# The second attention's queries projected with features on partitions, their RMS factor moved to the normaliser, and the k and v projections reordered

## The diff under test

q is no longer made tile by tile. `queries_of(e)` makes a chunk of 128 features for all 512 tokens: the weight slice is the stationary operand, the transposed tokens are the moving one. The result already lies as `qrT` wants it, so `qs`, its scaling and the 16 transposes of `transpose_q` go. ACT applies weight and ReLU straight from PSUM and also squares the chunk. DVE sums the squares over the chunks, turns them in blocks of 32 and reduces them to the mean square of each token; ACT takes the root; DVE writes rms times 1e-6 into `den_eps`, which takes the place of the constant in line 1212.

The projections then run as k0, v0, both remaining `transpose_x1`, k1, v1, the four chunks of q, k2, k3, v2, v3, in other banks. The sum for `kv` runs over tiles outside and chunks inside, waiting for k and v of one tile at a time. All four `linear` stand ahead of `transpose_heads(0)`. The split of v's weight stands ahead of that of q's.

```diff
-W2_ORDER = ("out", "q", "v")
+W2_ORDER = ("out", "v", "q")
-W2_LOW_ORDER = ("q", "v", "out")
+W2_LOW_ORDER = ("v", "q", "out")
@@ scalar
-                act.activation(qs[:, t, :], bank[:, KQV_BANKS[(3 * t + 1) % 6], :], ACT.Copy,
-                               scale=rrms[:, t, 1:2]).then_inc(qs_ready, 1)
+            def queries(c):
+
+                act.wait_ge(q2_psum, c + 1)
+                act.activation(qrT[:, c, :], bank[:, QT_BANKS[c], :], ACT.Relu, scale=col("qn", c)).then_inc(qrT_ready, 1)
+                act.activation(squares[:, c, :], bank[:, QT_BANKS[c], :], ACT.Square).then_inc(squares_ready, 1)
+
+            square_of(0)
+            keep_v(0)
+            high_xT(2 * TT + 2, X1_BANKS)
+            high_xT(2 * TT + 3, X1_BANKS)
+            square_of(1)
+            keep_v(1)
+            for c in range(C):
+                queries(c)
+            square_of(2)
+            act.wait_ge(sum_step, C + P // QB + 2)
+            act.activation(rms_q, mean_sq, ACT.Sqrt).then_inc(rmsq_ready, 1)
+            square_of(3)
+            keep_v(2)
+            keep_v(3)
@@ vector
+            for c in range(1, C):
+                add_squares(c)
+            dve.wait_ge(sum_step, C - 1)
+            dve.transpose(flipped_sq[:], squares[:, 0, :]).then_inc(sum_step, 1)
+            dve.wait_ge(sum_step, C)
+            dve.reduce_sum(parts_sq[:, 0, :], flipped_sq[:].rearrange("p (b k) -> p b k", k=QB), AX.X).then_inc(sum_step, 1)
...
-                dve.tensor_scalar(norm[:, t].rearrange("p (b g) h -> p b g h", b=2), la[:, :, :, P:VW], DEN_EPS, None,
+                dve.tensor_scalar(norm[:, t].rearrange("p (b g) h -> p b g h", b=2), la[:, :, :, P:VW], den_eps[:, t:t + 1], None,
@@ tensor
-            def transpose_q(t):
-                pe.wait_ge(qs_ready, t + 1)
-
-                wait(pe, qrT_ready, t - 1)
-                for c in range(C):
-                    ins = pe.transpose(bank[:, QT_BANKS[t % 2], c * P:(c + 1) * P], qs[:, t, c * P:(c + 1) * P], ident[:])
-                ins.then_inc(qsT_psum, 1)
+            def queries_of(e):
+                pe.wait_ge(w2_ready, 2 * 2)
+                pe.wait_ge(xl_ready, 3 * TT)
+                if e == 2:
+                    pe.wait_ge(kw_ready, 1)
+                if e == 3:
+                    pe.wait_ge(v_ready, 1)
+                project(QT_BANKS[e], [cut(w2["q"], c, e * P, (e + 1) * P) for c in range(C)],
+                        [cut(xT, c, 0, T) for c in range(C)]).then_inc(q2_psum, 1)
+
+            keys_of(0)
+            values_of(0)
+            transpose_x1(2)
+            transpose_x1(3)
+            keys_of(1)
+            values_of(1)
+            for e in range(C):
+                queries_of(e)
+            keys_of(2)
+            keys_of(3)
+            values_of(2)
+            values_of(3)
+
+            pe.wait_ge(pads_ready, 1)
+            pe.wait_ge(squares_ready, C)
+            for t in range(TT):
+                pe.wait_ge(k_ready, t + 1)
+                pe.wait_ge(v_ready, t + 1)
                 for c in range(C):
-                for t in range(TT):
                     ins = pe.matmul(bank[:, KV_BANKS[c], 0:VW], ks[:, t, c * P:(c + 1) * P], vs[:, t, c, :],
                                     start=(t == 0), stop=(t == TT - 1))
...
-            for t in range(TT - 1):
+            for t in range(TT):
                 linear(t)
...
             transpose_heads(0)
-            linear(TT - 1)
             transpose_heads(1)
```

More of the change, by code:

```diff
@@ L178, in perceiver_block @@
         square = at(48, "square", [P, D])
-        qs = at(64, "qs", [P, TT, D])
+        heads = at(64, "heads", [P, TT, D])
+        squares = at(64, "squares", [P, C, T])
+        flipped_sq = at(50, "flipped_sq", [P, T])
         ks = at(72, "ks", [P, TT, D])
@@ L331, in perceiver_block @@
         rrms_ready = sem("rrms_ready")
-        qs_ready = sem("qs_ready")
+        squares_ready = sem("squares_ready")
+        sum_step = sem("sum_step")
+        rmsq_ready = sem("rmsq_ready")
         kw_ready = sem("kw_ready")
@@ L776, in _ @@
             for h in range(2):
+                high_w2("v", h)
+            for h in range(2):
                 high_w2("q", h)
-            for h in range(2):
-                high_w2("v", h)
             for t in range(TT):
@@ L786, in _ @@
                     high_xT(2 * TT + 1, X1_BANKS)
[L788 to L801, removed]
@@ L824, in _, with square_of, keep_v @@
-            queries(TT - 1)
+            act.wait_ge(w2_ready, 2)
+            def square_of(t):
+                act.wait_ge(k2_psum, t + 1)
+                wait(act, k_ssq, t)
+                act.activation(square[:], bank[:, K_BANKS[t], :], ACT.Square,
+                               accum_out=ssq[:, t:t + 1]).then_inc(k_ssq, 1)
+                act.wait_ge(ms_ready, t + 1)
+                act.activation(rms[:, t:t + 1], rms[:, t:t + 1], ACT.Sqrt).then_inc(rms_ready, 1)
+            def keep_v(t):
+                act.wait_ge(v2_psum, t + 1)
+                act.copy(vs[:, t, :, 0:P], bank[:, V_BANKS[t], :].rearrange("p (c k) -> p c k", c=C)).then_inc(v_ready, 1)
@@ new lines, in _ @@
+            dve.wait_ge(sum_step, C + 1)
+            for g in range(1, P // QB):
+                dve.tensor_copy(parts_sq[0:QB, g, :], parts_sq[g * QB:(g + 1) * QB, 0, :]).then_inc(sum_step, 1)
+            dve.wait_ge(sum_step, C + P // QB)
+            dve.reduce_sum(mean_sq, parts_sq[0:QB].rearrange("p g b -> p b g"), AX.X).then_inc(sum_step, 1)
+            dve.wait_ge(sum_step, C + P // QB + 1)
+            dve.tensor_scalar(mean_sq, mean_sq, 1.0 / D, RMS_EPS, ALU.mult, ALU.add).then_inc(sum_step, 1)
@@ L1203, in _ @@
+            scale_k(2)
+            relu_k(2)
+            dve.wait_ge(rmsq_ready, 1)
+            for g in range(P // QB):
+                dve.tensor_scalar(den_eps[g * QB:(g + 1) * QB, :], rms_q.rearrange("p (t g) -> p g t", g=P // QB)[:, g, :],
+                                  DEN_EPS, None, ALU.mult).then_inc(sum_step, 1)
+            scale_k(3)
+            relu_k(3)
+            dve.wait_ge(sum_step, C + P // QB + 2 + P // QB)
             dve.wait_ge(masks_ready, MASKS)
@@ L1584, in _, with keys_of @@
[L1584 to L1591, removed]
+            pe.wait_ge(k2_ready, 2)
+            def keys_of(t):
+                pe.wait_ge(xl_ready, 2 * TT + t + 1)
+                if t < 2:
+                    pe.wait_ge(x1_ready, 2 * t + 1)
+                if t == 2:
+                    pe.wait_ge(kw_ready, 2)
+                if t == 3:
+                    pe.wait_ge(v_ready, 2)
+                project(K_BANKS[t], [cut(xT, c, t * P, (t + 1) * P) for c in range(C)],
+                        [cut(w2["k"], c, 0, D) for c in range(C)]).then_inc(k2_psum, 1)
@@ new lines, in values_of @@
+            def values_of(t):
+                pe.wait_ge(w2_ready, 2)
+                if t < 2:
+                    pe.wait_ge(x1_ready, 2 * t + 2)
+                else:
+                    pe.wait_ge(xl_ready, 2 * TT + t + 1)
+                project(V_BANKS[t], [cut(xT, c, t * P, (t + 1) * P) for c in range(C)],
+                        [cut(w2["v"], c, 0, D) for c in range(C)]).then_inc(v2_psum, 1)
+            def queries_of(e):
[7 more added lines that the diff above has]
+                        [cut(xT, c, 0, T) for c in range(C)]).then_inc(q2_psum, 1)
```

100 lines of the change are left out of this document (35 added, 65 removed).

## The program it belongs to

```python
qkv = x @ W_qkv                       # x is the layer-normed [512, 512]
q, k, v = jnp.split(qkv, 3, axis=-1)
q = rmsnorm(q, qn_w)                  # w * q * rsqrt(mean(q*q) + 1e-6), the mean over all 512 features
k = rmsnorm(k, kn_w)
q, k, v = map(split_heads, (q, k, v)) # 16 heads of 32
q = relu(q); k = relu(k)
kv = einsum('bhnd,bhne->bhde', k, v)
out = einsum('bhnd,bhde->bhne', q, kv)
normalizer = einsum('bhnd,bhd->bhn', q, k.sum(axis=2)) + 1e-6
out = out / normalizer[..., None]
return out @ W_out + b_out
```

## Where the time went without the edit

| | us |
|---|---|
| median of 3 runs | 538.21 (537.74 to 538.25) |
| the profiled execution | 538.51 |
| its span in the profile | 536.7 |
| PE busy, share of the span | 528.3, 98% |
| DVE busy | 360.8, 67% |
| ACT busy | 249.7, 47% |
| POOL busy | 198.6, 37% |

### Its profile

How to read it: one execution, slowest core, us unless ns; L and a number is a source line. 1 busy time by engine, 2 the same in 40 slices (tenths; PEclk the granted TensorE clock), 3 DMA queues, 4 the chain that set the end, 5 groups by cost and what they waited for, 6 DMA issues and landing times.

```text
span 536.7 us, 6796 instructions
## 1 busy us (share of the span) xinstructions
PE 528.3 (98%) x2450; PEld 439.2 (82%) x2450; DVE 360.8 (67%) x618; ACT 249.7 (47%) x415; POOL 198.6 (37%) x134
## 2 busy tenths in 40 slices
PE   8899999999999999999999999999999999999997
PEld 7788788888888888888888888888888888888886
DVE  5474656876567866566878554999966517538757
ACT  5652343755544544454545354557365452551210
POOL 2629041321311222234144432547359929800000
PEclk9999999999999999999999999999999999999999
DMA  8801323242332224422322221243421304200002
GB/s 286 324 22 56 119 79 110 88 156 79 102 134 78 78 85 151 149 87 79 133 103 79 80 74 45 78 158 117 151 85 34 124 2 152 84 1 0 1 1 78
DMA packets 15152, 51.58 MB, mean 96 GB/s; under 512 B 1808, under 2 KB 2320, under 8 KB 14480
## 3 DMA queue, kind: packets, MB, share of 16 engines
q1 hardware_dynamic: 15120, 51.16, 26.9%
HBM read 50.11 MB, written 1.05 MB: 95 GB/s over the span
## 4 chain that ended last, share of the span: by engine, by line
PE 95%; DVE 2%; DMA 1%; SPq 1%; ACT 1%; issue 0%
PE bank L1372 27%; PE bank L1479 11%; PE bank L1480 11%; PE bank L1478 11%; PE bank L1467 11%; PE bank L1469 10%; PE bank L1468 10%; PE bank L1362 1%; DMA wv_raw<-wv_in 1%; PE bank L1592 1%; PE bank L1601 1%; DVE ct_l L958 0%; DVE xT_l L909 0%; PE bank L1720 0%; PE bank L1554 0%
## 5 line engine op out<-in xcount | busy, mean ns | idle before, releaser
L554 POOL TENSOR_TENSOR cn_l<-raw_n,cn_h 128x1024 fp32r<-128x1024 f32 x32 | 77.7, 2428 | 197.3 <-ACT cn_h L713 197.3
L731 ACT COPY ring<-bank 128x512 f32<-128x512 f32 x64 | 37.7, 589 | 149.7 <-PE bank L1469 149.4
L1467 PE MATMUL bank<-qk_h,ct_h 128*128 128x512 f32 x256 | 99.7, 389 | 1.1 <-DVE top L1028 1.1
L1028 DVE TENSOR_TENSOR top<-top,bank 128x512 f32<-128x512 f32 x60 | 41.2, 686 | 87.4 <-ACT ring L731 86.9
L1469 PE MATMUL bank<-qk_h,ct_l 128*128 128x512 f32 x256 | 99.6, 389 | 0.0
L1468 PE MATMUL bank<-qk_l,ct_h 128*128 128x512 f32 x256 | 99.6, 389 | 0.0
L1478 PE MATMUL bank<-ph,cn_h 128*128 128x512 f32 x256 | 99.6, 389 | 0.0
L1479 PE MATMUL bank<-pl,cn_h 128*128 128x512 f32 x256 | 99.6, 389 | 0.0
L1480 PE MATMUL bank<-ph,cn_l 128*128 128x512 f32 x256 | 99.6, 389 | 0.0
L1467 PEld LDWEIGHTS bank<-qk_h,ct_h 128*128 128x128 f32 x256 | 48.1, 188 | 11.5 <-DVE ct_l L958 1.5
L1468 PEld LDWEIGHTS bank<-qk_l,ct_h 128*128 128x128 f32 x256 | 48.1, 188 | 10.0
(11 more groups left out here) (237 smaller groups left out, 868.3 us busy)
## 6 DMA issues: line engine op xcount, KB each, us to landing
raw_t<-ctx_t SPq DMA_DIRECT2D x32, 512.0 KB, 4.2
raw_n<-ctx_n SPq DMA_DIRECT2D x32, 512.0 KB, 3.3
piece_raw<-pieces SPq DMA_DIRECT2D x12, 512.0 KB, 3.3
xs<-x SPq DMA_DIRECT2D x4, 256.0 KB, 5.2
wq_raw<-wq_t SPq DMA_DIRECT2D x4, 256.0 KB, 6.3
wk_raw<-wk_in SPq DMA_DIRECT2D x1, 1024.0 KB, 7.7
w_k_raw<-wqkv_in SPq DMA_DIRECT2D x1, 1024.0 KB, 7.3
w_out_raw<-wout_in SPq DMA_DIRECT2D x1, 1024.0 KB, 5.4
```

Source lines behind the costliest of these rows:

```text
L554: pool.tensor_tensor(cn[p % CNB][1][:], raw_n[p % 2][:], cn[p % CNB][0][:].bitcast(F32), ALU.subtract).then_inc(cnl_ready, 1)
L1028: dve.tensor_tensor(top[:], top[:], bank[:, S_BANKS[i % 2], :], ALU.max).then_inc(max_done, 1)
L1467: pe.matmul(bank[:, dst, :], ct[i // 2 % 2][0][:, c, keys], qk[0][:, c, :], start=(c == 0), stop=False)
```

## On the chip

About level: a run takes 0.33% less time than it did.

| | before | after |
|---|---|---|
| median of the runs beside each other, us | 538.50 (20 runs, 537.71 to 540.23) | 537.03 (20 runs, 536.55 to 538.47) |
| profiled execution, us | 538.51 | 536.98 |
| its span, us | 536.7 | 535.2 |
| PE records | 2450 | 2434 |

The ratio is 0.9967, with a 95% interval of 0.9960 to 0.9975. By the ratio the kernel is faster by 1.78 us, between 1.35 and 2.15; the medians differ by 1.47. The forecast was 537.3 us and minus 0.95 us. So the time lies in the range, but the gain is larger than the likeliest case said, and it falls in the class "faster by over 0.2%", which had 0.30, and not in "within 0.2%", which had 0.63.

What follows compares the result with a forecast made beforehand. PE was taken to bound the kernel, busy almost without a gap in this stage. Minus 1.86 us (projections), 0 (sum) and plus 0.90 (`linear(3)`) gave minus 0.96, so 537.3 us from 538.21; range 536.3 to 538.0.

Steps and rivals of the forecast that it cites:

- likeliest case: Whole kernel: minus 0.96 us from the stage, about 537.3 us; chance 0.70.
- Part 1: Projections on PE: q's 16 transposes go, so the sum for `kv` starts 1.86 us earlier.
- Part 2: Sum for `kv`: 0 us change, its inputs ready in time, v3 2.0 us and k3 3.0 us early.
- The last add: DVE's final add of q's squares over the chunks, priced at 0.98 us.
- The small steps behind it: DVE's block transpose and first reduction, bounded by 0.98 us each, then five small steps, bounded by 0.30 us.
- some 4 to 5 us: q's new arithmetic beside 48 matmuls of k and v: its cost on the path if that cover were gone.
- Part 3: `linear(3)` moved ahead of the head transposes: plus 0.90 us, about 1.0 us of idle PE before `w_out`.
- the lag: First mask product, about 0.5 us behind its matmuls: could cost up to 0.25 us before `linear(0)`, taken as 0.
- a mask product that `linear(0)` waits for: Between the sum for `kv` and `linear`: listed as a sign that the prediction was wrong.
- the full gain: Rival: no gap opens before `w_out` and all 1.86 us is kept, 536.35 us; chance 0.12.
- The clock did not fall in the new gap: Rival: clock falls to 1.2 GHz before `w_out`, plus 2.72 us, 540.0 us; gain gone from 4 slow matmuls; chance 0.04.
- DVE and ACT were not late: Rival: late inputs make PE wait before the sum's last four matmuls; 540.25 us if 5 us late; chance 0.04.

Runs made afterwards that it cites:

- three-add kernel: Kernel after with three more adds of `squares` on DVE between the queries' mean square and the scaling of k2: 536.94 us, ratio 0.9975.
- eight-add kernel: Kernel after with eight more adds of `squares` on DVE between the queries' mean square and the scaling of k2: 546.47 us, ratio 1.0138.
- both experiments on `linear`: `linear(3)` back between the head transposes in the kernel after: 536.25 us, ratio 0.9952; all four `linear` ahead in the kernel before: 539.08 us, ratio 1.0012.
- with GpSimd held back: Kernel after with eight more DVE adds of `squares`, and GpSimd waiting until the last `linear` is done: 539.27 us, ratio 1.0018.

## Afterwards

### Why the prediction was right and where it was wrong

*Part 1.* Minus 1.86 was forecast and minus 1.88 measured; PE is busy all the way from k0 into the sum, as the pieces rebuilt from starts said. What the prediction did not price is that this rests on the new order of the sum. It put that order at 0, which holds as a cost; the old order would have taken 0.99 us of the gain.

*Part 2.* k3 is 3.8 us early (3.0 at least was forecast), v3 2.1 (2.0). ACT's two new operations took 0.69 and 0.59 us, as priced. The last add was not: it took 1.71 us and was priced at 0.98, from an add of an earlier stage. The small steps behind it stayed under their bounds, so their sum held. The three-add kernel shows the cover, the eight-add kernel its end. That "some 4 to 5 us" would be on the path without the cover no run tests. What the prediction did not see is that a late DVE holds up the copy of v2 as well as k3, and that it runs into GpSimd's splits: with these the wait is 7.5 us and not 2.0.

*Part 3.* The wait of about 1.0 us ahead of `w_out` came at 1.05 to 1.1, and both experiments on `linear` put its cause where the prediction did. `linear` took 0.14 us more, within the bounds of 0 to 0.25 for the lag, and the sum's 0.09 the other way pays for most of it. The prediction's list of signs had a mask product that `linear(0)` waits for under wrong; it came, but small.

*The step that failed* is the last one of the sum: "The profiled execution took 538.51 us, so I expect 538.51 - 0.96 = 537.55 for its like." It carries the 0.96 us of the stage over to the whole time as if what lies around the span stayed. The span does fall by that much, from a median of 536.2 to 535.2. But the time outside it, in two sessions, falls by another 0.5 us or so, from 2.2 to 2.4 in the median to 1.77, and that goes with the 16 records by which PE's program is shorter and with a last transfer of instructions that no profiled run of the shorter program has. With these records put back the gain is 0.97 us (0 to 1.9), the forecast's size. The two add up to 1.5 us, which is the difference of the medians, 538.50 - 537.03 = 1.47; the ratio's interval begins just below, at 1.35. That they are the two terms of the run on record is argued and not shown, since the spans of before are not recorded there. The absolute forecast of 537.3 lies within 0.3 us of the median after partly by luck: the three runs that it was taken from, 538.21, were 0.29 us below the later median of before, and this hides half of what the gain was short.

*The rivals.* The gap opened, so the full gain did not come, though one line brings it. The clock did not fall in the new gap: it reads 1.00 in the stretch behind the wait, and the 12 matmuls of the first projection take 3.01 us against 2.98 in the earlier trace rows. A longer wait did cost it: behind the 7.5 us of the eight-add kernel it reads 0.50, behind the 2.0 us with GpSimd held back the same matmuls kept their pace. The Trainium skill ("TensorE: Matmul & The Clock Gate", section "HAM oscillation — how this bites in real kernels") says that a long enough wait for data puts TensorE back to its low clock, so that the work behind it starts slow. The eight-add kernel agrees, and the wait of 1.05 us shows no such fall. The rival's "from 4 slow matmuls on" is one too few: 4 x 0.2265 = 0.91 us is still below the 0.96. DVE and ACT were not late; with 2.13 us of adds they are not either, and with 5.76 they are, at the price above.

### What to carry to other kernels

Moving a short piece of PE work from behind a transpose to ahead of it cost here what it had covered there, 0.9 us: look up which engine's chain it was hiding, and leave it in place if nothing else hides that chain. Work that leaves the path may have been cover for something else; here it was worth its full price because the next consumer takes its inputs one by one, and in the old order of the sum half of the gain turned into a wait. Set a forecast against several runs' span and their time outside it apart, since the two need not move together.

### What the runs showed of the hardware

- The time of a run outside the profile's span went with the length of PE's program: with 2450 records its median was 1.86 to 2.52 us by session, with single runs up to 4.30, and with 2434 or 2436 it stayed between 1.74 and 1.97. The three profiled runs with over 2 us outside have one more transfer of instructions behind the span, and the nine with 1.74 to 1.97 have none. Whether the length itself decides stays open, and so does where between 2436 and 2450 records the change lies.
- Four writes of 32x4 on DVE took 4.39 us beside GpSimd's splits and 0.73 without them, six times as long, and a 128x512 ReLU 2.16 instead of 0.43.
- Behind a wait of 7.5 us PE's granted clock read 0.50 (1.2 GHz), and 16 records took 3.45 us. Behind a wait of 2.0 us the same records took 2.05, and behind one of 1.05 us the clock read 1.00.
- The start of the first long piece of projections scattered between 20.06 and 21.25 us in the profiles of the kernels with 7 warming rounds, and by 0.92 us for one and the same kernel. So a difference of half a microsecond between two spans says nothing before the start is taken off.
